# Sixteen-head attention: five kinds of step cut into halves of 256 columns, the key sums given to GpSimd, one scatter moved

## The chip, the core and the metric

The kernel runs on one core of one Trainium2 chip. The metric is the time on the device of one execution in microseconds (us), the median of several runs. TensorE (PE) multiplies matrices into PSUM, VectorE (DVE) and ScalarE (ACT) work on PSUM and SBUF, GpSimd (POOL) on SBUF alone, SyncE (SP) issues DMAs. PEld in the tables is TensorE's loading of weights.

## The reference

Input x is 8 sequences of 512 rows of 128 numbers. Two layers follow one another; the change touches the second one's expert layer, which has an attention with 16 heads inside.

```python
x = x + L0_attn(layernorm(x))        # one head, gaussian mask on the scores
x = x + L0_ffn(layernorm(x))         # 16 experts, 256 places each
x = x + L1_attn(layernorm(x))        # one head
x = x + L1_ffn(layernorm(x))         # below

# L1_ffn(src): 16 heads of 8 columns, 4 experts
q, k, v = [(src @ W + b).reshape(B, T, 16, 8) for W, b in ((Wq, bq), (Wk, bk), (Wv, bv))]
probs = softmax(einsum('bqhd,bkhd->bhqk', q, k) * 8 ** -0.5)
attn = einsum('bhqk,bkhd->bqhd', probs, v).reshape(B, T, 128) @ Wo + bo
x = layer_norm(src + attn, ln1_g, ln1_b)
keys = (x @ router_w + router_b)[..., 0]
expert = remainder(floor(keys).astype(int32), 4)
ff = the chosen expert: relu(x @ W1[e] + b1[e]) @ W2[e] + b2[e]
return layer_norm(x + ff, ln2_g, ln2_b)
```

## The kernel before

The program is a row of stages: the first attention, its expert layer, the second attention, the sixteen heads, and the last expert layer. Each engine has its own function for a stage (`heads_pe`, `heads_act`, `heads_dve`, `heads_pool`, `heads_sp`), and works through it in the order in which it is written. Engines meet at semaphores alone.

In the heads stage the 16 heads of a batch (one of 8 sequences) are taken as 4 groups of 4. The function `units(u)` is the order of the work, shared by TensorE, ScalarE and VectorE: for each of 256 steps u it lists the units done in that step. There are 32 steps in a batch, 8 in a group; in the tables below (g, i) is group and step in the group, so (0, 5) is step 5 of a batch and (1, 4) step 12. The units are:

- `S`: two score products (L893), queries along the partitions, for two heads. VectorE takes the row maxima of both in one instruction (L1058) and puts them negated into `mrow`. Step u issues the `S` that lies 11 steps ahead (`LEAD`).
- `q2`: turns the maxima of a group by four transposing products and adds the queries (L969, L971); ScalarE copies the sum to `qs2` (L1025). One for each group, in its predecessor's step 6. So the product of the next unit comes out with the maximum already taken off.
- `T`: the scores again with keys along the partitions (L904), two in each step; ScalarE takes the exponential (L1010).
- mixing: the exponentials times the values (L918), four products of 256 columns after each step (`halves`). After 16 of them ScalarE copies the sums (`pair_out`, L1034) in step 2 or 18.
- for the next batch: `xT` turns the normalised rows (L937, copy L1012), `Q` and `K` (L940, copies with bias L1015, L1018), `V` (L945, L1023). GpSimd then splits queries and keys into fp16 parts (`split`, L1214, L1216), and SP issues 24 DMAs that spread them over the partitions (`spread_pieces`, L1281). The first `S` of the next batch, in step 21, waits for all of them.
- for the batch before: `BT` (transposes, two halves; VectorE divides by the sums, L1072, L1073), `AT` (L982, L1027), `WO` (the out product, L986; VectorE adds it to the rows and takes mean and variance, L1078 to L1088).
- `RK`, at the end of batches 2, 4, 6 and 7 and after all: ranks of the rows of one round within their expert (L953 to L958), placed by VectorE (`place`). Before it, in step 29, VectorE has chosen the experts from the keys (`choose`, L1100).

Units that ScalarE empties (`T`, `xT`, `Q`, `K`, `V`, `q2`, `AT`) take turns through three PSUM banks: a product waits until the third unit before it has been copied out (`ring_t`). The others (`S`, `BT`, `WO`, `RK`) go through two pairs of banks (`ring_s`) that VectorE empties. TensorE's program order holds for both.

GpSimd, per batch b: split of batch b+1, `normalised` rows of b+2, in b = 3, 5, 7 the scatter of a round's rows to their expert (`dispatch`, L1247, by indirect DMA), then `norm1` of batch b-1: the layer norm's rows and the product of each row with the router's weights (L1238), into `dots`. ScalarE sums these products in step 27 (`key_sums`, L1039), four instructions. After batch 7 GpSimd does the last two rounds and the last deviation (L1221, L1222).

## Time and profile before

| | us |
|---|---|
| median of 3 runs | 888.17 (885.52 to 888.6) |
| the profiled execution | 887.89 |
| its span, first to last instruction | 886.1 |
| TensorE, VectorE, ScalarE, GpSimd busy in the span | 719.1, 590.2, 509.6, 365.2 |
| heads stage, first maximum to the last copy of the out product | 372 to 745 |
| row maxima L1058, 256 of them | 299.0 busy, 13% of the chain that ended last |
| exponentials L1010, 512 of them | 266.7 busy |
| mixing L918 and exponent products L904 | 160.3 and 134.6 busy |

Busy time is time in which an engine had an instruction at work; a group's idle time before it, and who ended it, tells who was late. In a timeline a row joins neighbouring instructions of one kind (x8 is eight of them), begins with its start and its length in us, and ends with the idle time before it where there was some. Lengths of neighbours overlap a little, so that costs are best read from one start to the next. The mean granted clock of TensorE is 0.929 of full speed.

### The profile page before, as it was taken

What the parts mean: (1) busy time and instruction counts of PE and PEld (TensorE: products, weight loads), DVE (VectorE), ACT (ScalarE), POOL (GpSimd) and SP (SyncE); (2) the same over time, 40 slices, a digit from 0 to 9 for tenths busy, and PEclk for the clock granted to TensorE, in tenths of its full rate; (3) what the DMA queues carried; (4) which work ended last, traced back from release to release, by engine and by line L of the source; (5) the groups of instructions that cost most, each with busy time, mean ns of one, the idle gap of its engine ahead of it and who ended that gap; (6) DMA issues with size and microseconds to landing.
All of it is one profiled execution on the core that took longest, in us unless ns stands there. A gap on an engine that the chain in (4) does not pass through costs nothing.

```text
span 886.1 us, 16108 instructions
## 1 busy us (share of the span) xinstructions
PE 719.1 (81%) x5778; PEld 416.9 (47%) x5778; DVE 590.2 (67%) x1337; ACT 509.6 (58%) x1109; POOL 365.2 (41%) x398
## 2 busy tenths in 40 slices
PE   2999987399659999289999999999999895297860
PEld 1566666289627777123333333333333332186760
DVE  2467877233246665379898989898989984255662
ACT  1454553033125555049888888988898884165540
POOL 5165686400187545520333336232713232235654
PEclk9999999599869999659999999999999999599995
DMA  4997000168310000200000002000201000556630
GB/s 153 354 421 304 13 16 21 44 164 229 106 34 24 10 6 1 36 8 30 14 24 14 25 10 76 9 30 5 81 7 33 32 19 25 179 166 186 203 104 23
DMA packets 39008, 71.70 MB, mean 81 GB/s; under 512 B 5638, under 2 KB 29183, under 8 KB 36369
## 3 DMA queue, kind: packets, MB, share of 16 engines
q1 hardware_dynamic: 33504, 59.40, 20.1%
q0 software_dynamic: 4800, 9.82, 3.5%
q10 hardware_dynamic: 624, 1.45, 0.6%
q8 instruction: 46, 0.75, 0.4%
q14 instruction: 34, 0.27, 0.1%
HBM read 33.82 MB, written 31.68 MB: 74 GB/s over the span
## 4 chain that ended last, share of the span: by engine, by line
PE 49%; DVE 19%; issue 9%; ACT 8%; DMA 6%; POOL 6%; ACTq 1%; POOLq 0%; SPq 0%; DVEq 0%
DVE mrow L1058 13%; PE psum L918 7%; PE psum L341 7%; PE psum L364 6%; ACT shared L1010 5%; PE psum L904 4%; DMA out<-yo,ids 4%; PE psum L317 3%; PE psum L733 3%; PE psum L745 3%; POOL out L1453 3%; PE psum L351 2%; PE psum L331 2%; PE psum L940 1%; PE psum L893 1%
## 5 line engine op out<-in xcount | busy, mean ns | idle before, releaser
L1058 DVE TENSOR_REDUCE mrow<-psum 128x2 f16<-128x1024 f32 x256 | 299.0, 1223 | 39.5 <-PE psum L893 36.5
L1010 ACT ACTIVATE shared<-psum 128x512 f32<-128x512 f32 x512 | 266.7, 604 | 32.6 <-PE psum L904 27.8
L918 PE MATMUL psum<-shared,vh 128*32 128x256 f32 x2048 | 160.3, 391 | 0.0
L904 PE MATMUL psum<-qs,ks 32*128 32x512 f16 x512 | 134.6, 389 | 4.0 <-ACT shared L1010 3.6
L893 PE MATMUL psum<-ks,qs 32*128 32x512 f16 x512 | 101.6, 398 | 21.7 <-DMA ks<-khi 13.4
L904 PEld LDWEIGHTS psum<-qs,ks 32*128 32x128 f16 x512 | 39.8, 91 | 122.1 <-ACT shared L1010 82.8
L444 ACT ACTIVATE pr<-psum,nmax 128x512 f32<-128x512 f32 x64 | 43.9, 686 | 85.0 <-DVE nmax L550 84.3
L1214 POOL CAST qhi<-qT 128x512 f16<-128x512 f32 x8 | 4.9, 609 | 164.1 <-ACT qT L1015 152.1
L364 PEld LDWEIGHTS psum<-vv,pr 128*128 128x128 f32 x512 | 64.4, 192 | 15.5 <-issue 15.2
L918 PEld LDWEIGHTS psum<-shared,vh 128*32 128x32 f32 x2048 | 42.3, 108 | 58.8 <-issue 41.1
L364 PE MATMUL psum<-vv,pr 128*128 128x128 f32 x512 | 68.3, 276 | 0.0
L341 PE MATMUL psum<-kT,qT 128*128 128x512 f32 x128 | 65.8, 617 | 2.0 <-DVE kT L542 1.0
L550 DVE TENSOR_REDUCE nmax<-psum 128x1 f32<-128x512 f32 x64 | 43.9, 686 | 33.3 <-PE psum L341 33.3
L665 POOL DMA_INDIRECT x_rows<-expert_rows,slot_all x32 | 32.8, 1024 | 78.4 <-DMA expert_rows<-yo 69.8
L1247 POOL DMA_INDIRECT slots<-x_rows,slot_all x32 | 31.7, 989 | 41.7 <-DVE slot_all L1118 33.2
L1453 POOL DMA_INDIRECT out<-yo,ids x38 | 41.7, 1098 | 9.8 <-issue 9.8
L317 PE MATMUL psum<-xnT,w_all 128*128 128x512 f32 x68 | 38.0, 673 | 8.5 <-DVE x_rows L562 5.8
L451 ACT COPY pr<-psum 128x512 f32<-128x512 f32 x64 | 36.5, 589 | 9.3 <-PE psum L351 9.3
L893 PEld LDWEIGHTS psum<-ks,qs 32*128 32x128 f16 x512 | 24.0, 91 | 35.0 <-DVE mrow L1058 16.5
L351 PE MATMUL psum<-w_all,pr 128*128 128x128 f32 x256 | 39.2, 276 | 0.0
L1322 PE MATMUL psum<-exT,shared 128*128 128x256 f32 x152 | 37.9, 395 | 1.2 <-ACT exT L1352 1.2
L1361 ACT ACTIVATE pr<-psum,shared 128x256 f32<-128x256 f32 x76 | 30.6, 469 | 13.5 <-PE psum L1322 13.2
(203 smaller groups left out, 1236.3 us busy)
## 6 DMA issues: line engine op xcount, KB each, us to landing
shared<-experts SPq DMA_DIRECT2D x35, 578.0 KB, 4.2
slots<-rg SPq DMA_DIRECT2D x17, 1040.0 KB, 26.8
rg<-slots SPq DMA_DIRECT2D x19, 260.0 KB, 3.7
x_rows<-x SPq DMA_DIRECT2D x8, 256.0 KB, 2.8
slots<-rg SPq DMA_DIRECT2D x2, 1024.0 KB, 6.1
rg<-slots SPq DMA_DIRECT2D x16, 128.0 KB, 2.4
expert_rows<-yo SPq DMA_DIRECT2D x16, 128.0 KB, 4.1
qs<-qhi SPq DMA_DIRECT2D x64, 32.0 KB
```

Of the source, the lines that this page charges most:

```text
L317: nc.tensor.matmul(bank[1 + n][:, :], W(name + of), xnT[:, :], start=True, stop=True).then_inc(s[name + "_ps"], 1)
L341: nc.tensor.matmul(bank[4 + t % 2][:, :], qT[:, t * P:(t + 1) * P], kT[:, :], start=True, stop=True).then_inc(s["s_ps"], 1)
L351: ins = nc.tensor.transpose(bank[6 + t % 2][:, c * P:(c + 1) * P], pr[:, t % 2, c * P:(c + 1) * P], W("ident"))
L364: ins = nc.tensor.matmul(bank[Z_BANK[t]][:, 0:D], prT[:, t % 2, c * P:(c + 1) * P], vv[:, c, :], start=(c == 0), stop=(c == T - 1))
L444: nc.scalar.activation(pr[:, t % 2, :], bank[4 + t % 2][:, :], ACT.Exp, bias=nmax[:, t:t + 1], accum_out=rsum[:, t:t + 1]).then_inc(s["p"], 1)
L550: nc.vector.tensor_reduce(nmax[:, t:t + 1], bank[4 + t % 2][:, :], AX, ALU.max, negate=True).then_inc(s["nmax"], 1)
L893: ins = nc.tensor.matmul(bank[first + a], qs1[rows, par, g, t * P:(t + 1) * P], ks[rows, par, g, :], start=True, stop=True)
L904: nc.tensor.matmul(x, ks[rows, n // G % 2, n % G, c * P:(c + 1) * P], qs2[rows, n % 2, :], start=True, stop=True).then_inc(s["t_full"], 1)
L918: ins = nc.tensor.matmul(MIX[32 * j:32 * j + 32, part], vh[:, n // G % 2, at:at + 32], ptm[:, m % 4, j, part], start=(n % 2 == 0 and c == ...
L1010: ins = nc.scalar.activation(ptm[:, m % 4, k % 4, :], x, ACT.Exp, scale=SCALE_H)
L1058: return nc.vector.tensor_reduce(mrow[:, n % 2, t, 32 * j + 24:32 * j + 57:32], pair, AX, ALU.max, negate=True)
L1453: nc.gpsimd.indirect_dma_start(out=out, out_offset=bass.IndirectOffsetOnAxis(ap=ids[:, u % NX, t:t + 1], axis=0), in_=yo[:, u % NX, t, :], ...
```

## The change

Five kinds of unit become two of 256 columns each: `xT` in steps 0 and 1 (before: 1), `Q` in 3 and 4 (before: 3), `K` in 5 and 7 (before: 4), `V` in 17 and 20 (before: 8), `q2` in steps 2 and 6 of the group before (before: 6). `BT` moves from steps 5 and 7 to 6 and 8, the second `WO` from 14 to 15. Waits for a whole unit become waits for its half or for the second half. The key sums leave ScalarE: GpSimd adds halves of `dots` onto each other, seven additions behind L1238, each waited for. The third scatter moves behind `norm1` in batch 7.

```diff
@@ -813,10 +813,10 @@
 
             if u < 0:
                 at = [("S", (u + LEAD) // 8, (u + LEAD) % 8)]
-                if u == 4 - LEAD:
-                    at.append(("V", 0, 0))
-                if u == -2:
-                    at.append(("q2", 0, 0))
+                if u in (4 - LEAD, 5 - LEAD):
+                    at.append(("V", 0, u + LEAD - 4))
+                if u in (-5, -2):
+                    at.append(("q2", 0, (u + 5) // 3))
                 return at
...
@@ -830,16 +830,17 @@
                 at.append(("S", (u + LEAD) // 8, (u + LEAD) % 8))
             at.append(("T", n, 2 * i + 1))
             if b + 1 < B:
-                ahead = {(0, 1): "xT", (0, 3): "Q", (0, 4): "K", (1, 0): "V"}
+                ahead = {(0, 0): ("xT", 0), (0, 1): ("xT", 1), (0, 3): ("Q", 0), (0, 4): ("Q", 1), (0, 5): ("K", 0),
+                         (0, 7): ("K", 1), (2, 1): ("V", 0), (2, 4): ("V", 1)}
                 if (g, i) in ahead:
-                    at.append((ahead[g, i], b + 1, 0))
+                    at.append((ahead[g, i][0], b + 1, ahead[g, i][1]))
             if b > 0:
-                behind = {(0, 5): ("BT", 0), (0, 7): ("BT", 1), (1, 1): ("AT", 0), (1, 3): ("AT", 1),
-                          (1, 4): ("WO", 0), (1, 6): ("WO", 1)}
+                behind = {(0, 6): ("BT", 0), (1, 0): ("BT", 1), (1, 1): ("AT", 0), (1, 3): ("AT", 1),
+                          (1, 4): ("WO", 0), (1, 7): ("WO", 1)}
                 if (g, i) in behind:
                     at.append((behind[g, i][0], b - 1, behind[g, i][1]))
-            if i == 6 and n + 1 < B * G:
-                at.append(("q2", n + 1, 0))
+            if i in (2, 6) and n + 1 < B * G:
+                at.append(("q2", n + 1, i // 4))
             if u % 32 == 31 and b in ROUND_OF:
                 at.append(("RK", ROUND_OF[b], 0))
             return at
@@ -897,7 +898,7 @@
             def turned(unit):
                 _, n, k = unit
                 if k == 0:
-                    pe.wait_ge(s["t_free"], T_NO["q2", n, 0] + 1)
+                    pe.wait_ge(s["t_free"], T_NO["q2", n, 1] + 1)
...
-                        pe.wait_ge(s["t_free"], T_NO["V", n // G, 0] + 1)
+                        pe.wait_ge(s["t_free"], T_NO["V", n // G, 1] + 1)
...
 
             def do(unit):
                 kind, b, k = unit
+                part, tiles = slice(k * PAIR, (k + 1) * PAIR), (2 * k, 2 * k + 1)
...
                 if kind == "xT":
                     pe.wait_ge(s["xn"], b + 1)
-                    for t in range(T):
-                        ins = nc.tensor.transpose(x[:, t * P:(t + 1) * P], xh[:, t, :], W("ident"))
+                    for a, t in enumerate(tiles):
+                        ins = nc.tensor.transpose(x[:, a * P:(a + 1) * P], xh[:, t, :], W("ident"))
                 elif kind in ("Q", "K"):
-                    pe.wait_ge(s["t_free"], T_NO["xT", b, 0] + 1)
-                    ins = nc.tensor.matmul(x, W("qh" if kind == "Q" else "kh"), xnT[:, :], start=True, stop=True)
+                    pe.wait_ge(s["t_free"], T_NO["xT", b, k] + 1)
+                    ins = nc.tensor.matmul(x[:, 0:PAIR], W("qh" if kind == "Q" else "kh"), xnT[:, part],
+                                           start=True, stop=True)
                 elif kind == "V":
                     if b == 0:
                         pe.wait_ge(C1["xT"], B + 1)
-                    for t in range(T):
-                        ins = nc.tensor.matmul(x[:, t * D:(t + 1) * D], xnT[:, t * P:(t + 1) * P], W("vh"),
+                    for a, t in enumerate(tiles):
+                        ins = nc.tensor.matmul(x[:, a * D:(a + 1) * D], xnT[:, t * P:(t + 1) * P], W("vh"),
                                                start=True, stop=True)
...
                 elif kind == "q2":
-                    pe.wait_ge(s["s_free"], S_NO["S", b, 7] + 1)
-                    for t in range(T):
-                        nc.tensor.matmul(x[:, t * P:(t + 1) * P], mrow[:, b % 2, t, :], C("ident"),
-                                         start=(t == 0), stop=False)
-                    ins = nc.tensor.matmul(x, C("ident"), qs1[:, b // G % 2, b % G, :], start=False, stop=True)
+                    pe.wait_ge(s["s_free"], S_NO["S", b, 4 * k + 3] + 1)
+                    for a, t in enumerate(tiles):
+                        nc.tensor.matmul(x[:, a * P:(a + 1) * P], mrow[:, b % 2, t, :], C("ident"),
+                                         start=(a == 0), stop=False)
+                    ins = nc.tensor.matmul(x[:, 0:PAIR], C("ident"), qs1[:, b // G % 2, b % G, part],
+                                           start=False, stop=True)
...
+                part = slice(k * PAIR, (k + 1) * PAIR)
...
                 elif kind == "xT":
-                    ins = nc.scalar.copy(xnT[:, :], x)
+                    ins = nc.scalar.copy(xnT[:, part], x[:, 0:PAIR])
                 elif kind == "Q":
                     act.wait_ge(s["q_split"], b)
-                    ins = nc.scalar.activation(qT[:, :], x, ACT.Identity, bias=W("bqh"))
+                    ins = nc.scalar.activation(qT[:, part], x[:, 0:PAIR], ACT.Identity, bias=W("bqh"))
                 elif kind == "K":
                     act.wait_ge(s["k_split"], b)
-                    ins = nc.scalar.activation(kT[:, :], x, ACT.Identity, bias=W("bkh"))
+                    ins = nc.scalar.activation(kT[:, part], x[:, 0:PAIR], ACT.Identity, bias=W("bkh"))
                 elif kind == "V":
                     if b >= 2:
                         act.wait_ge(s["pv"], 32 * (b - 1))
-                    dst = vh[:, b % 2, VPAD:].rearrange("p (a e) -> p a e", e=32)
-                    ins = nc.scalar.copy(dst[:, :, 0:DH], x.rearrange("p (a e) -> p a e", e=DH))
+                    dst = vh[:, b % 2, VPAD:].rearrange("p (a e) -> p a e", e=32)[:, 2 * NH * k:2 * NH * (k + 1), 0:DH]
+                    ins = nc.scalar.copy(dst, x[:, 0:PAIR].rearrange("p (a e) -> p a e", e=DH))
                 elif kind == "q2":
-                    ins = nc.scalar.copy(qs2[:, b % 2, :], x)
+                    ins = nc.scalar.copy(qs2[:, b % 2, part], x[:, 0:PAIR])
...
-
-            def key_sums(b):
-                act.wait_ge(F["dot"], b + 1)
-                for i in range(T):
-                    ins = nc.scalar.activation(dots[:, i, :], dots[:, i, :], ACT.Identity,
-                                               accum_out=one["key"][:, b * T + i:b * T + i + 1])
-                ins.then_inc(F["key"], 1)
...
-                if 32 <= u < STEPS and u % 32 == 27:
-                    key_sums(u // 32 - 1)
...
                 if b >= 2:
-                    p.wait_ge(s["t_full"], T_NO["xT", b - 1, 0] + 1)
+                    p.wait_ge(s["t_full"], T_NO["xT", b - 1, 1] + 1)
...
-                        p.wait_ge(s["t_free"], T_NO[name.upper(), b, 0] + 1)
+                        p.wait_ge(s["t_free"], T_NO[name.upper(), b, 1] + 1)
...
@@ -1233,10 +1229,15 @@
                 nc.gpsimd.tensor_tensor(xw, xw, R("b1").unsqueeze(1).broadcast_to([P, T, D]), ALU.add
                                         ).then_inc(F["x1"], 1)
                 p.wait_ge(F["x1"], b + 1)
-                if b > 0:
-                    p.wait_ge(F["key"], b)
-                nc.gpsimd.tensor_tensor(dots, xw, R("rw").unsqueeze(1).broadcast_to([P, T, D]), ALU.mult
-                                        ).then_inc(F["dot"], 1)
+                lines["gpsimd"](nc.gpsimd.tensor_tensor(dots, xw, R("rw").unsqueeze(1).broadcast_to([P, T, D]), ALU.mult))
+                width = D // 2
+                while width > 1:
+                    lines["gpsimd"](nc.gpsimd.tensor_tensor(dots[:, :, 0:width], dots[:, :, 0:width],
+                                                            dots[:, :, width:2 * width], ALU.add))
+                    width //= 2
+                nc.gpsimd.tensor_tensor(one["key"][:, b * T:(b + 1) * T].unsqueeze(2), dots[:, :, 0:1], dots[:, :, 1:2],
+                                        ALU.add).then_inc(F["key"], 1)
+                p.wait_ge(F["key"], b + 1)
 
...
-                if b in (3, 5, 7):
+                if b in (3, 5):
                     dispatch((b - 3) // 2)
                 if b > 0:
                     norm1(b - 1)
+                if b == 7:
+                    dispatch(2)
             dispatch(len(ROUNDS) - 2)
             deviation1(B - 1)
             p.wait_ge(F["x1"], B)
```

## Rows read from the trace of the kernel before

**Rows 1.** Stretches, one whole batch: engines' busy us (x instructions), granted clock, DMA

```profile
447.24:491.84 44.60, 42.65 (x441) 15.92 (x440) 40.61 (x46) 39.73 (x85) 13.94 (x14) 1.00 0.06 19
```

**Rows 2.** Table of waits of VectorE, 402 to 740 us: total us, times, longest

```profile
DVE mrow L1058 <- PE psum L893: 19.2, 29, 1.8
```

**Rows 3.** Timeline of VectorE: start, length, line, operation, count, idle time before

```profile
562.33 3.49 DVE L1058 TENSOR_REDUCE mrow<-psum 128x2 f16<-128x1024 f32 x3 [0.46 <-PE psum L893]
566.03 2.36 DVE L1058 TENSOR_REDUCE mrow<-psum 128x2 f16<-128x1024 f32 x2 [0.20 <-PE psum L893]
568.64 1.23 DVE L1058 TENSOR_REDUCE mrow<-psum 128x2 f16<-128x1024 f32 x1 [0.26 <-PE psum L893]
571.69 1.23 DVE L1058 TENSOR_REDUCE mrow<-psum 128x2 f16<-128x1024 f32 x1 [1.81 <-PE psum L893]
...
573.55 2.56 DVE L1058 TENSOR_REDUCE mrow<-psum 128x2 f16<-128x1024 f32 x2
...
578.61 5.00 DVE L1058 TENSOR_REDUCE mrow<-psum 128x2 f16<-128x1024 f32 x4 [0.65 <-PE psum L893]
```

**Rows 4.** Timeline of TensorE, steps 3 to 6 of batch 4

```profile
567.12 1.13 PE L940 MATMUL psum<-xnT,w_all 128*128 128x512 f32 x2
...
571.22 0.38 PE L904 MATMUL psum<-qs,ks 32*128 32x512 f16 x1
...
571.55 0.66 PE L977 MATMUL psum<-w_all,otm 128*128 128x128 f32 x4
572.13 0.64 PE L918 MATMUL psum<-shared,vh 128*32 128x256 f32 x8
572.71 0.38 PE L904 MATMUL psum<-qs,ks 32*128 32x512 f16 x1
...
573.30 0.40 PE L969 MATMUL psum<-c_all,mrow 128*128 128x128 f16 x4
...
573.84 0.64 PE L918 MATMUL psum<-shared,vh 128*32 128x256 f32 x8
```

**Rows 5.** Timeline of ScalarE, key sums and a copy of 256 columns

```profile
557.48 0.31 ACT L1039 ACTIVATE xg<-xg 128x128 f32<-128x128 f32 x1
...
558.65 3.04 ACT L1010 ACTIVATE shared<-psum 128x512 f32<-128x512 f32 x6
...
579.54 0.38 ACT L1027 COPY atT<-psum 128x256 f32<-128x256 f32 x1
```

**Rows 6.** Timeline of GpSimd, batch 7 and the end of the stage

```profile
700.82 1.07 POOL L1247 DMA_INDIRECT slots<-x_rows,slot_all  x1 [14.68 <-DVE slot_all L1118]
702.20 0.98 POOL L1247 DMA_INDIRECT slots<-x_rows,slot_all  x1 [0.30 <-issue]
...
721.40 0.20 POOL L1221 TENSOR_TENSOR var<-mv,eps 128x4 f32<-128x4 f32 x1 [10.55 <-DVE mv L1088]
...
727.70 1.27 POOL L1238 TENSOR_TENSOR xg<-x_rows,r_all 128x512 f32<-128x512 f32 x1
...
748.12 0.20 POOL L1221 TENSOR_TENSOR var<-mv,eps 128x4 f32<-128x4 f32 x1 [2.02 <-DVE mv L1088]
```

**Rows 7.** Timeline of SP, first and last issue of one batch's 24

```profile
435.99 1.39 SPq L1281 DMA_DIRECT2D qs<-qhi  x2
...
452.41 0.67 SPq L1281 DMA_DIRECT2D ks<-khi  x1
```

**Rows 8.** Chain of waits, the landing of the spread pieces

```profile
368.50 2.98 DMA ks<-khi
```

**Rows 9.** Timeline of TensorE, the score of step 21 in batch 1

```profile
458.96 0.39 PE L893 MATMUL psum<-ks,qs 32*128 32x512 f16 x2
```

**Rows 10.** Timeline of VectorE, lead-in and batch 0

```profile
379.01 9.20 DVE L1058 TENSOR_REDUCE mrow<-psum 128x2 f16<-128x1024 f32 x8 [0.98 <-PE psum L893]
...
392.21 1.23 DVE L1058 TENSOR_REDUCE mrow<-psum 128x2 f16<-128x1024 f32 x1 [1.47 <-PE psum L893]
396.38 2.36 DVE L1058 TENSOR_REDUCE mrow<-psum 128x2 f16<-128x1024 f32 x2 [2.94 <-PE psum L893]
```

## The prediction

> **What bounds the kernel now.** I read the chain of waits on the page first: its largest entry is the vector engine's row maxima (L1058), and they lie in one stage, the sixteen heads, from 372 to 747 us. There the view by stretches shows three engines nearly full at once: in a whole batch of 44.60 us the vector engine works 40.61, TensorE 42.65 (its ends are modelled), ScalarE 39.73 [rows 1]. The vector engine has the most work that no edit can thin out: 32 maxima of 1.13 us each (three in 3.49, so (3.49 - 1.23) / 2), and the rest on top. So the stage can shrink by the time that the vector engine stands idle in it. The table of waits gives that: 19.2 us in 29 waits for the score products of L893 between 402 and 740 us, that is in batches 1 to 6, 3.2 a batch [rows 2]. The timeline shows where, in the turn from batch 3 to 4: 0.46 at step 31, 0.20 at step 2, 0.26 at step 4, 1.81 at step 5, 0.65 at step 9 [rows 3]. So the stall is one of order: TensorE issues in program order, its score product stands behind a block, and only two score pairs fit ahead.
>
> What stands in front: Q and K, 1.13 long each, in steps 3 and 4, then the first transposes of the batch before, 0.66 long and 0.58 to the next instruction [rows 4]; so I count 1.06 for Q or K, the last 0.07 lying under the next. A plain step on TensorE is 0.33 (two exponent products and a score pair) and 0.58 (mixing), 0.91 together [rows 4], against 1.13 on the vector engine and 0.98 on ScalarE (two exponentials, six in 3.04, so 0.49 apart) [rows 5]. An extra block above 0.22 puts TensorE behind.
>
> **The change part by part.**
>
> Halves of rows, Q, K in steps 0 to 7. What must be done ahead of the score of step 5, before: TensorE 5 x 0.91 + 0.58 (rows, taken as the equal transposes) + 2 x 1.06 = 7.25; vector engine 5 x 1.13 = 5.65. The excess is 1.6; 2.27 was measured (0.20 + 0.26 + 1.81), so the handing over between engines costs 0.7 beside it. After, with half of K moved to step 5 and half to step 7: TensorE 4.55 + 0.58 + 0.28 (half a q2; a whole one is 0.54 [rows 4]) + 2 x 0.55 = 6.5. ScalarE: ten exponentials 4.9, two half row copies and a half q2 at 0.28 each (the 256-wide copy lasts 0.38, 0.10 of it under its neighbour [rows 5]), two halves of Q, the mixing copy 0.49. Half a Q with bias lies between 0.28 and the length of a whole 512-wide pass, 0.59 (3.04 - 5 x 0.49); I take 0.38, near the copy. That is 7.0, so now ScalarE leads, 1.35 over the vector engine. Add 0.7 for handing over; take off what is queued for the vector engine at step 0, between nothing and one maximum (1.13), more than before because ScalarE no longer overruns (next part): I take 0.9. About 1.1 a batch stays, bounds 0.3 to 2.5. The 0.65 behind V goes: step 8 now has 0.58 of transposes where V was, and the vector engine's own work on these takes 0.73 (573.55 - 571.69 - 1.13) [rows 3], which covers it. V's halves, 0.55 each, come in steps 17 and 20, where the plain steps beside them give 0.22 back each and two queued pairs cover the rest; were that cover gone, 0.65 a batch would return, 3.9.
>
> Key sums off ScalarE: 1.17 a batch (558.65 - 557.48) [rows 5]. The vector engine's 0.46 behind them [rows 3] goes where no placing follows; after a placing (batches 2, 4, 6) TensorE waits for the vector engine anyway and nothing is won. Extra copies: eight halves more a batch, each 2 x 0.28 - 0.49 = 0.07, or about 0.18 for Q and K, 0.8 in all; ScalarE still ends 0.4 lighter.
>
> The Trainium skill ("VectorE: DVE Perf Modes", section on the TRN2 errata) speaks against halves: a fixed cost is paid by every instruction, so tiles of 512 or more are advised; its table has 172 cycles for ScalarE reading PSUM. An estimate from that page, at its 1.2 GHz, is 0.14 us for each of eight extra copies, 1.15 a batch against my 0.8, so about 2 us less gain in the sum over six batches. The trace shows that neighbours overlap by 0.10, so I keep 0.07.
>
> Sum over batches 1 to 6: 19.2 - 6 x 1.1 = 12.6 gained, bounds 4.2 to 17.4. Each pause also makes a maximum last 1.23 instead of 1.13; some 17 of 29 go: 1.7 (none to 2.9).
>
> Batch 0 and the lead-in. The vector engine waits 1.47 and 2.94 behind Q and K, and 0.98 behind V [rows 10]. Nothing in steps 0 to 9 of this batch is removed, only spread, so of 4.4 I take 3.0 (none to 4.4), and of 0.98, with two maxima of cover for two halves, 0.8.
>
> Key sums on GpSimd. Six additions on 256, 128, 64, 32, 16, 8 numbers and a last one on 4, each waited for. On 512 one such operation lasts 1.27 (the product with rw at 727.70), on 4 it lasts 0.20 (721.40) [rows 6]; a straight line between gives 0.74, 0.47, 0.33, 0.27, 0.23, 0.21, 0.20 = 2.45, with 0.08 between neighbours 3.0. Bounds: all at 0.20, 2.0; all at 1.27, 9.5. GpSimd's rows run 7.6 (721.40 to 728.97) [rows 6], so keys are ready 10.6 after the mean and variance, nine to ten steps after step 16; the choice on the vector engine is at step 29. Covered in batches 2, 4, 6, up to about 8 for the tree.
>
> Third scatter and the end. Before it ran at 700.82, eight issues of 1.28, long over when the mean came at 721.4 [rows 6]. Now it runs after the keys: 728.97 + 3.0 + 10.3 = 742.3, then the four issues of the fourth round, 5.1, so GpSimd is free at 747.4. The second half of the out product comes a step later: 748.5. It is wanted for the last deviation, at 748.12 before [rows 6], and 1.1 earlier now, for ScalarE alone paces the last steps and is 1.17 lighter. So 1.1 is won, and GpSimd gives it back with 0.4 more: I book +0.4, bounds -0.6 (a tree of 2.0) to +6.9 (of 9.5).
>
> Spread of the pieces (24 issues on SP). They begin when the queries are split, which waits for the second half, a step later but after shorter steps: 0.4 later. Before, issues ran from 435.99 to 452.41 [rows 7]; landing takes 2.98 [rows 8], so 455.4; the score of step 21 that reads them came at 458.96 [rows 9]. Room 3.6, less 0.4: 3.2 a batch, and I forecast 2.4 gained (12.6 and 1.7 over 6). It costs nothing, but little is left above. The other moves by one step (the transposes and the out product of the batch before) leave TensorE the same work, and rows of the next batch still wait for step 1 of this one; nothing is booked for them.
>
> Sum: 12.6 + 1.7 + 3.0 + 0.8 - 0.4 = 17.7. The profiled execution took 887.89 (span 886.1), 0.3 below the median 888.17, so I make no correction: 870.2. With all bounds at their ends the own range would run from 863 to 883; I put it at 863 to 878.
>
> **The rivals.**
>
> Slower: each half is one more turn through the ring of three PSUM banks between TensorE and ScalarE, 8 more on 74 a batch. If each costs a stop on the vector engine, as the overrun of ScalarE did, 0.46 [rows 3], that is 8 x 7 x 0.46 = 26 against 17.7: 896. It decides from 0.31 a turn. For: handing over already showed 0.7 in five steps. Against: where ScalarE is full its copies stand 0.49 apart with the same ring [rows 5].
>
> ScalarE stays the bound from step 0 to 8, so that the 1.81 is only dealt out over more steps: 0.46 + 0.65 on four batches, 0.65 on two, 5.7, with 1.5 in batch 0: 881. For: ScalarE at 7.0 is hardly under TensorE's old 7.25.
>
> The end pays: a tree near 9.5 makes the last deviation wait, 6.5 more: 877. For: seven short waits in a row. Against: the 0.20 of a short operation.
>
> The spread becomes the wait: with landing or splitting 2 us longer, room is 1.2 a batch, 7 over six, and 3 in batch 0: 878.
>
> **How the numbers follow.** Forecast 0.60; ScalarE as bound 0.17; the end 0.07; the spread 0.07; slower 0.09. Less than 0.5%, 4.4 us, can't be told from no change here. Faster than 883.7: the forecast nearly whole (0.59), the end and the spread 0.13, ScalarE's case 0.12, together 0.84; same 0.09; slower 0.07. Leaving out the slower case and the thin end below gives 862 to 884.
>
> **What would show it.** Right: the 1.81 at step 5 shrinks below 1.3, the one at step 9 and the 0.46 vanish, whole batches near 42 us, keys ready before step 29, GpSimd without a gap before the last deviation. Wrong: waits for L893 above 15 us in sum, or the vector engine idle behind every half; a choice that waits for GpSimd; scores of step 21 released by a DMA. It is wrong above all if the vector engine's idle time stays while its work does not change.

## The result, and the profile after

The changed kernel takes **895.38 us** (median of 4, 893.32 to 896.27) against 888.38 before beside it: ratio **1.0083 [1.0056, 1.0110]**. Measured again later it gave 897.09, ratio 1.0100 [1.0071, 1.0130]. It is slower; the forecast was 870.2.

First the view by stretches, one whole batch (step 21 to step 21), columns as in [rows 1], and a stretch of 5.5 us further on:

```profile
459.41:504.23 44.82, 42.94 (x452) 16.67 (x451) 40.68 (x47) 39.38 (x85) 16.36 (x22) 1.00 0.06 19
609.50:615.00 5.50, 5.50 (x44) 1.51 (x40) 3.94 (x8) 2.70 (x6) 0.00 (x0) 0.50 0.00 0
```

The batch has not become shorter, 44.82 where it was 44.60, with the same work on the vector engine. The table of its waits in the same stretch as [rows 2], 402 to 740 us:

```profile
DVE mrow L1054 <- PE psum L894: 26.7, 44, 1.4
```

These waits are more in sum (19.2 before) and in number (29 before), none of them as long as the 1.81. The vector engine's timeline in the turn from batch 3 to 4 and on to step 21 answers to [rows 3] (... marks rows left out):

```profile
567.82 2.57 DVE L1054 TENSOR_REDUCE mrow<-psum 128x2 f16<-128x1024 f32 x2 [0.24 <-PE psum L894]
571.64 1.23 DVE L1054 TENSOR_REDUCE mrow<-psum 128x2 f16<-128x1024 f32 x1 [1.25 <-PE psum L894]
573.16 1.23 DVE L1054 TENSOR_REDUCE mrow<-psum 128x2 f16<-128x1024 f32 x1 [0.29 <-PE psum L894]
...
576.43 1.23 DVE L1054 TENSOR_REDUCE mrow<-psum 128x2 f16<-128x1024 f32 x1 [0.19 <-PE psum L894]
...
582.27 1.23 DVE L1054 TENSOR_REDUCE mrow<-psum 128x2 f16<-128x1024 f32 x1 [0.33 <-PE psum L894]
...
596.06 4.82 DVE L1054 TENSOR_REDUCE mrow<-psum 128x2 f16<-128x1024 f32 x4 [1.36 <-PE psum L894]
```

The rows with a wait are, in order, steps 3, 5, 6, 8, 12 and 21. The 1.81 at step 5 is 1.25; the 0.46 and the 0.65 are gone. New is 1.36 at step 21, in all seven batches in which V is built (1.22 to 1.37). TensorE's timeline at that place in batch 0, and ScalarE's, show where it comes from:

```profile
411.01 0.39 PE L894 MATMUL psum<-ks,qs 32*128 32x512 f16 x2
412.00 0.39 PE L905 MATMUL psum<-qs,ks 32*128 32x512 f16 x1 [0.60 <-ACT shared L1015]
412.48 0.71 PE L948 MATMUL psum<-w_all,xnT 128*128 128x128 f32 x4
413.13 1.07 PE L919 MATMUL psum<-shared,vh 128*32 128x256 f32 x16
414.13 0.39 PE L905 MATMUL psum<-qs,ks 32*128 32x512 f16 x1
414.13 0.39 PE L894 MATMUL psum<-ks,qs 32*128 32x512 f16 x2
```

```profile
410.57 0.38 ACT L1030 CAST qs<-psum 128x256 f16<-128x256 f32 x1
410.82 0.62 ACT L1039 COPY otm<-psum 128x512 f32<-128x512 f32 x1
411.30 2.11 ACT L1015 ACTIVATE shared<-psum 128x512 f32<-128x512 f32 x4
```

Between the scores of steps 20 and 21 (411.01, 414.13) lie 3.12 us, where two maxima give 2.3 of cover. TensorE stands 0.60 for ScalarE, which has the turned maxima and the mixing copy to do, then issues V's half (0.65) and then **both** mixing halves: the row of L919 has 16 products and 1.07, not 8 and 0.64, since the function `halves` holds step 19's back to step 20. So the mixing isn't spread as evenly as the list of units ahead of the prediction has it: steps 3 and 19 have none of it, steps 4 and 20 both halves. No DMA ends this wait; TensorE issues without a gap up to the score.

The end of the stage, GpSimd and then the vector engine, beside [rows 6]:

```profile
729.12 0.20 POOL L1217 TENSOR_TENSOR var<-mv,eps 128x4 f32<-128x4 f32 x1 [35.50 <-DVE mv L1084]
...
736.78 2.58 POOL L1235 TENSOR_TENSOR xg<-xg 128x256 f32<-128x256 f32 x6
739.44 0.20 POOL L1238 TENSOR_TENSOR r_key<-xg 128x4 f32<-128x4 f32 x1
740.46 1.07 POOL L1248 DMA_INDIRECT slots<-x_rows,slot_all  x1 [0.82 <-POOL r_key L1238]
...
755.72 0.24 POOL L1217 TENSOR_TENSOR var<-mv,eps 128x4 f32<-128x4 f32 x1
```

```profile
752.82 0.38 DVE L1084 BATCH_NORM_AGGREGATE mv<-stats 128x2 f32<-128x6 f32 x4
757.17 1.14 DVE L1131 SCALAR_TENSOR_TENSOR x_rows<-x_rows,rstd,r_all 128x128 f32<-128x128 f32 x4 [2.80 <-POOL rstd L1218]
```

Twelve scatters, one every 1.28, keep GpSimd until 755.7; the last means are there at 753.2, and L1131 waits 2.80 (0.28 before).

**Where 5.40 us of span went** (886.1 to 891.5), by the first maximum of the stage, the maximum of step 5 in batches 1 and 6, and the last rows (L1135, now L1131): earlier stages -1.64 (372.27, 370.63); lead-in and batch 0 +0.06; batches 1 to 5 +5.03 (225.67, 230.70); to the last rows +4.18 (87.31, 91.49); the last stage -2.23, whose part from its first vector instruction varies by 4.2 (116.1 in the changed kernel, 120.3 in e8) between traces with that code the same. Of the 5.03, 2.2 are a fall of TensorE's clock after the second placing (the row at 609.50, granted clock 0.50): a second trace of this kernel has none there and gives 228.46, +2.8. These 2.8 are three plain batches at +0.22 and two with a placing at +1.07 (47.01, 45.94 before): the key sums' gain, measured below, shows in the plain ones alone. Of the 4.18, 2.4 go when the third scatter is put back (e1 below, which has its clock falls at the same places).

### The profile page after: what moved, and what is told of

It is laid out like the page before. It is cut to its first block, busy times and chain, and to the rows that moved or that the text cites. A ratio compares the mean times of both kernels' runs of the same rounds, so it can differ in the third digit from the quotient of the medians.

```text
span 891.5 us, 16352 instructions
## 1 busy us (share of the span) xinstructions
PE 724.2 (81%) x5838; PEld 422.3 (47%) x5838; DVE 591.8 (66%) x1337; ACT 507.8 (57%) x1114; POOL 382.6 (43%) x447
## 4 chain that ended last, share of the span: by engine, by line
PE 53%; DVE 13%; ACT 10%; issue 9%; DMA 6%; POOL 5%; ACTq 1%; POOLq 0%; SPq 0%; DVEq 0%
PE psum L919 9%; ACT shared L1015 8%; DVE mrow L1054 8%; PE psum L341 6%; PE psum L364 6%; PE psum L905 5%; DMA out<-yo,ids 4%; PE psum L317 3%; PE psum L733 3%; PE psum L745 3%; POOL out L1456 3%; PE psum L351 2%; PE psum L942 2%; PE psum L331 2%; PE psum L948 1%
## 5 line engine op out<-in xcount | busy, mean ns | idle before, releaser
L1015 ACT ACTIVATE shared<-psum 128x512 f32<-128x512 f32 x512 | 269.7, 603 | 51.9 <-PE psum L905 46.9
L919 PE MATMUL psum<-shared,vh 128*32 128x256 f32 x2048 | 162.8, 397 | 0.0
L905 PE MATMUL psum<-qs,ks 32*128 32x512 f16 x512 | 132.5, 394 | 6.7 <-ACT shared L1015 6.1
L894 PE MATMUL psum<-ks,qs 32*128 32x512 f16 x512 | 103.5, 403 | 17.2 <-DMA ks<-khi 13.6
L919 PEld LDWEIGHTS psum<-shared,vh 128*32 128x32 f32 x2048 | 42.5, 109 | 50.8 <-issue 35.5
L341 PE MATMUL psum<-kT,qT 128*128 128x512 f32 x128 | 64.0, 602 | 2.0 <-DVE kT L542 1.0
L784 DVE TENSOR_SCALAR pr<-psum,shared 128x256 f32<-128x256 f32 x32 | 14.0, 480 | 35.2 <-PE psum L733 35.2
```

The source lines that it names most:

```text
L341: nc.tensor.matmul(bank[4 + t % 2][:, :], qT[:, t * P:(t + 1) * P], kT[:, :], start=True, stop=True).then_inc(s["s_ps"], 1)
L894: ins = nc.tensor.matmul(bank[first + a], qs1[rows, par, g, t * P:(t + 1) * P], ks[rows, par, g, :], start=True, stop=True)
L905: nc.tensor.matmul(x, ks[rows, n // G % 2, n % G, c * P:(c + 1) * P], qs2[rows, n % 2, :], start=True, stop=True).then_inc(s["t_full"], 1)
L919: ins = nc.tensor.matmul(MIX[32 * j:32 * j + 32, part], vh[:, n // G % 2, at:at + 32], ptm[:, m % 4, j, part], start=(n % 2 == 0 and c == ...
L1015: ins = nc.scalar.activation(ptm[:, m % 4, k % 4, :], x, ACT.Exp, scale=SCALE_H)
```

## The experiments

The batch below is from the maximum of step 5 to the next one's, batch 1 to 2: **44.59** before, **44.82** changed. Such a length repeats between the plain batches of a trace (those without a placing at their end) within 0.02 mostly; medians carry the falls of the clock too. The diffs are abridged to the lines that decide.

**V alone, in the kernel before.**

```diff
-(1, 0): "V"
+(2, 1): "V", (2, 4): "V"     # halves
```

> The kernel before with one part of the change alone: V in halves at steps 17 and 20, not whole at step 8. Theory: the wait of 0.65 at step 9 goes and one of 1.0 to 1.4 at step 21 comes, in each batch: 2 to 5 us slower than before (0.2 to 0.6%). Rival A (the loss needs all the extra turns together, queries and keys above all): the wait at step 21 is under 0.4, and the kernel is the same or up to 4 us faster than before. Rival B (V costs nothing where it stands, the loss is the key sums on GpSimd): the same as A.

893.88, ratio 1.0062 [1.0041, 1.0083]. The vector engine at steps 21 and 23 of batch 1:

```profile
460.78 2.36 DVE L1058 TENSOR_REDUCE mrow<-psum 128x2 f16<-128x1024 f32 x2 [1.18 <-PE psum L893]
463.46 6.89 DVE L1058 TENSOR_REDUCE mrow<-psum 128x2 f16<-128x1024 f32 x6 [0.32 <-PE psum L893]
```

The 0.65 is gone; 45.30 a batch. This part alone makes the kernel slower, by 5.3. Rivals A and B fall.

**V's halves elsewhere, in the changed kernel.**

```diff
-(2, 1): ("V", 0), (2, 4): ("V", 1)
+(2, 3): ("V", 0), (2, 7): ("V", 1)
```

> The changed kernel with V's halves at steps 19 (where no mixing half stands) and 23 in place of 17 and 20 (where both halves of the mixing stand). Theory: the wait of 1.36 at step 21 falls to 0.7 or less in each of batches 0 to 6, 5 to 9 us shorter than the changed kernel (0.5 to 1.0%). Rival A (every further turn of the three-bank ring costs its handshake wherever it stands): the wait moves with V to step 20 or 24 at its size, no difference in time. Rival B (ScalarE is behind after the otm copy of step 18): the stall at step 20 stays, since the exps before it are as late, and less than 2 us are gained.

The wait falls to 0.30 and 0.38, 44.32 a batch, but the median is 895.26, ratio 1.0067 [1.0043, 1.0090]: 0.5 a batch and not the 0.7 to 1.3 that 5 to 9 us would be. Its trace has falls of the clock after the first and the second placing, the changed kernel's after the second and the third. Inconclusive by time, so the next three.

**V whole at 19; in halves both at 19; whole at 20.**

```diff
-(2, 1): ("V", 0), (2, 4): ("V", 1)
+(2, 3): ("V", whole)       # e14
+(2, 3): ("V", 0), ("V", 1) # e16
+(2, 4): ("V", whole)       # e17
```

> The changed kernel with V alone taken back to one whole pass, at step 19; the halves of the turned maxima and the late third scatter stay. Theory (e9's 43.24 a batch is 44.82 less 0.45 for the turned maxima, so V's share is 1.1): batches of 43.6 to 43.8, no wait above 0.5 at steps 20 to 22, 5 to 8 us shorter than the changed kernel (ratio to before 0.999 to 1.002). Rival (V and the turned maxima clog the ring only together): batches above 44.2.

> The changed kernel with V in its two halves, one behind the other, both at step 19. e14 (V whole at 19) has batches of 43.68, e2 (halves at 19 and 23) 44.32, the changed kernel (17 and 20) 44.82. Theory (the place decides, not the halving): 43.6 to 43.95 a batch. Rival (halving by itself costs 0.6: one more turn of the ring, 0.2 more on TensorE): 44.2 to 44.4.

> The changed kernel with V whole at step 20, where both mixing halves stand, one step behind e14's place. Theory (the place decides): the wait at step 21 is back and larger than 1.36, by up to the other half's 0.5; batches of 44.6 to 45.2 against e14's 43.68, no shorter than the changed kernel by more than 1 us. Rival (halving decides): as e14, 43.7, 8 us shorter than the changed kernel.

| V | batch | ratio to before |
|---|---|---|
| whole at 19 (e14) | 43.68 | 0.9996 [0.9975, 1.0017] |
| halves, both at 19 (e16) | 43.95 | 1.0010 [0.9994, 1.0026] |
| halves at 19, 23 (e2) | 44.32 | 1.0067 [1.0043, 1.0090] |
| whole at 20 (e17) | 44.46 | 1.0071 [1.0055, 1.0087] |
| halves at 17, 20 (changed) | 44.82 | 1.0100 [1.0071, 1.0130] beside e14 |

One step, 19 to 20, costs a whole V 0.78 a batch. The halving costs 0.27 at step 19 (e16 is at the end of its theory's range) and, with the first half at 17, 0.36 against e17. TensorE in e14, at the same place:

```profile
412.07 0.39 PE L894 MATMUL psum<-ks,qs 32*128 32x512 f16 x2
412.15 0.39 PE L905 MATMUL psum<-qs,ks 32*128 32x512 f16 x1
412.47 1.16 PE L948 MATMUL psum<-w_all,xnT 128*128 128x128 f32 x8
413.56 0.39 PE L905 MATMUL psum<-qs,ks 32*128 32x512 f16 x1
413.56 0.39 PE L894 MATMUL psum<-ks,qs 32*128 32x512 f16 x2
413.90 0.39 PE L905 MATMUL psum<-qs,ks 32*128 32x512 f16 x1
414.22 1.07 PE L919 MATMUL psum<-shared,vh 128*32 128x256 f32 x16
```

A score goes out (413.56) between V and the double mixing; with V at 20 none does, and the wait at step 21 is back (e17):

```profile
460.15 5.95 DVE L1054 TENSOR_REDUCE mrow<-psum 128x2 f16<-128x1024 f32 x5 [1.07 <-PE psum L894]
```

TensorE doesn't wait for ScalarE ahead of this V, so the double load is enough for 1.07; the 0.60 behind ScalarE is there with the halves only. e17's expectation missed the size (wait 1.07 and not above 1.36) and by 0.14 the batch; its sign held. With 897.09 for the changed kernel measured beside it, e14 is 9.8 shorter (5 to 8 expected; the batches give 7 x 1.14) and as long as before. So V in halves at 17 and 20, against V whole at 19, is worth the whole loss; against V's old place, step 8, it is 5.3 (e3).

**The turned maxima whole again.**

```diff
-if i in (2, 6) and n + 1 < B * G:    # halves
+if i == 6 and n + 1 < B * G:         # whole
```

> The changed kernel with the turned maxima whole again, one pass of 512 columns a head at steps 6, 14, 22, 30 (4 turns of the ring, 4 products and 4 copies fewer a batch). TensorE's rows: 0.64 a head as two halves, 0.54 whole, so 0.42 a batch less. Theory (TensorE's time counts): 2 to 5 us shorter than the changed kernel. Rival A (every turn of the ring costs its handing over, 0.46): 10 to 15 us shorter. Rival B (a whole pass at step 6 stands in front of a score like Q did): new waits of 0.3 or more at steps 7, 15, 23, 31, the same time or longer.

44.37 a batch, 0.45 shorter; 893.62, ratio 1.0070 [1.0055, 1.0084]. The four turns saved are worth 0.11 each, not 0.46. That is as much as TensorE's own time for them (two halves 0.65, a whole 0.54), but e5 below takes twice that time out of the same units and gains 0.04. So it isn't the products alone; what the turn and what ScalarE's copy costs was not told apart.

**Rows, queries and keys in halves, alone in the kernel before**.

```diff
-(0, 1): "xT", (0, 3): "Q", (0, 4): "K"
+(0, 0): ("xT", 0), (0, 1): ("xT", 1), (0, 3): ("Q", 0), (0, 4): ("Q", 1), (0, 5): ("K", 0), (0, 7): ("K", 1)
```

> The kernel before with one part alone: rows, queries and keys in halves at the changed kernel's steps 0, 1, 3, 4, 5, 7 (with the transposes and the out product moved as there), V whole at step 8, turned maxima whole, key sums on ScalarE. Theory (additive parts: 44.82 - 0.70 - 0.45 + 0.86 = 44.53 a batch against 44.60): the wait at step 5 is 1.25 in place of 1.81, but new ones of 0.2 to 0.3 beside it take back what it gives; the same as before within 2 us. Rival (the prediction's: this part gains 1.1 a batch): 7 us faster.

44.61 a batch; 889.08, ratio 1.0012 [0.9992, 1.0032]. At step 5 stands 1.25, and 0.17 (step 4), 0.29, 0.29, 0.34 around it:

```profile
436.16 1.23 DVE L1062 TENSOR_REDUCE mrow<-psum 128x2 f16<-128x1024 f32 x1 [1.25 <-PE psum L894]
437.69 1.23 DVE L1062 TENSOR_REDUCE mrow<-psum 128x2 f16<-128x1024 f32 x1 [0.29 <-PE psum L894]
...
441.16 1.23 DVE L1062 TENSOR_REDUCE mrow<-psum 128x2 f16<-128x1024 f32 x1 [0.29 <-PE psum L894]
442.73 0.36 DVE L1076 RECIPROCAL rch<-psum 128x32 f32<-128x32 f32 x1 [0.34 <-PE psum L980]
```

The part forecast to bring most brings nothing in a whole batch.

**Key sums on GpSimd, alone in the kernel before.**

```diff
-if 32 <= u < STEPS and u % 32 == 27:
-    key_sums(u // 32 - 1)       # ScalarE; the tree stands in norm1
```

> The kernel before with one part alone: the key sums by GpSimd's tree, the third scatter where it was. Theory: the waits of 0.46 behind ScalarE's key sums go (4 of them, 1.8 us) and choose(3) waits some 3 us less of its 8.6, which is hidden behind the copies and products of the end or brings up to 1.5: 1 to 3 us faster than before. Rival (GpSimd's trees are late for something: choose, the splits, the normalised rows): waits of DVE on L1238 in the middle of the run, the same or slower than before.

43.74 a batch where no placing follows, and 45.93 where one follows without a fall of the clock (45.94 before); 886.01, ratio 0.9970 [0.9952, 0.9988]. As expected; choose(3) waits 3.87. But with ScalarE lighter TensorE comes earlier to each placing and stands still longer there, 1.88 where it was 1.03; more on that at the end.

**The third scatter back ahead of norm1(6).**

```diff
-if b in (3, 5): ...        # and b == 7 behind norm1
+if b in (3, 5, 7): ...     # ahead of norm1
```

> The changed kernel with the third scatter put back ahead of norm1(6) on GpSimd; all else as changed. Theory (two places: V's second half at step 20, and the scatter at the end): mv(7) is not moved, GpSimd is free when it comes, so L1131 waits 0.3 us in place of 2.80, and the run is about 2.5 us (0.3%) shorter than the changed kernel, with the waits at steps 5 and 21 as they are (1.25 and 1.36). Rival (the whole loss is the longer turns of the ring and the end costs nothing): no difference. Rival (the scatter delays norm1(6) and so the key sums, and choose(3) waits longer): choose(3)'s wait of 5.06 grows to 10 and the end comes as late as in the changed kernel.

The vector engine's row at the end:

```profile
756.94 1.14 DVE L1131 SCALAR_TENSOR_TENSOR x_rows<-x_rows,rstd,r_all 128x128 f32<-128x128 f32 x4 [0.28 <-POOL rstd L1218]
```

The wait went as expected and choose(3)'s 5.01 did not grow. From step 5 of batch 6 to the last rows it takes 89.09, 91.49 in the changed kernel, so the trace shows 2.4 of the 2.5 expected; the median, 895.29, ratio 1.0062 [1.0037, 1.0087], can't show so little.

**What bounds a batch: TensorE lighter, vector engine lighter.**

```diff
-ins = nc.tensor.matmul(x[:, 0:PAIR], C("ident"), qs1[...], ...)    # e5
-pair = psum[...].rearrange("p (a n) -> p a n", a=2)
+pair = psum[...].rearrange("p (a n) -> p a n", a=2)[:, :, 0:384]     # e6
```

> The changed kernel with TensorE's product L974 left out (the queries' own part of the turned maxima isn't added, so the output differs); nothing else moves. In a batch this takes 8 products and 1.62 us of 42.95 off TensorE, which the trace shows with 1.87 us idle in a batch of 44.82; the vector engine's work (40.7) is the same. Theory (TensorE's program order is the bound of a batch, the waits of the vector engine are its shadow): 1.0 to 1.6 us a batch, 8 to 13 us shorter than the changed kernel. Rival (the vector engine bounds the stage, TensorE is late only at single steps, 2 to 5 and 20): under 0.6 a batch, less than 4 us.

> The changed kernel with the row maxima over 384 of each 512 columns (a quarter of the scores is left out of the maximum, so the output differs). That takes about 0.26 us off each maximum of 1.13, some 8 us of 40.7 a batch off the vector engine. Theory (TensorE is the bound): the batch goes from 44.82 to no less than TensorE's 42.95, at most 1.9 a batch, 15 us in all, 5 to 15 shorter than the changed kernel. Rival (the vector engine bounds the stage and its idle time is what can be won): 5 or more a batch, 40 us or more shorter.

The view by stretches, a plain batch of e5 and one of e6:

```profile
436.75:481.53 44.78, 42.82 (x441) 16.11 (x442) 40.49 (x47) 39.62 (x85) 16.11 (x21) 1.00 0.06 19
```

```profile
614.97:659.31 44.34, 42.68 (x449) 16.65 (x450) 33.67 (x46) 39.23 (x85) 24.30 (x29) 1.00 0.13 43
```

Seven us off the vector engine shorten a plain batch by 0.48 and the whole kernel by some 10 against the changed one, within the theory's 5 to 15 (884.73, ratio 0.9967 [0.9954, 0.9979]): by the traces 2.3 in batch 0, 6.5 in batches 1 to 5, of which 2.2 are the clock's fall that it doesn't have and 1.4 the three plain ones, and 3.8 from there to the last rows. The rival's 40 isn't there: the idle time is no store to draw from. But my theory fell too. Without L974 TensorE goes from L972 to the mixing in 0.22, not 0.33, first the changed kernel, then e5:

```profile
448.25 0.28 PE L972 MATMUL psum<-c_all,mrow 128*128 128x128 f16 x2
448.37 0.27 PE L974 MATMUL psum<-qs,c_all 128*128 128x256 f16 x1
448.58 0.42 PE L919 MATMUL psum<-shared,vh 128*32 128x256 f32 x4
...
450.01 0.28 PE L972 MATMUL psum<-c_all,mrow 128*128 128x128 f16 x2
450.23 0.42 PE L919 MATMUL psum<-shared,vh 128*32 128x256 f32 x4
```

Eight times that is 0.9 a batch, and not the expected 1.62; it gives 0.04 (900.34; the output differs, and from the last rows to the end it takes 140.5, 134.3 to 138.8 in the other traces, so only its heads are compared). TensorE's busy sum falls by 0.12 only (42.94, 42.82), so it is no fixed amount of work. Neither engine's sum is the bound; nearly full engines wait for one another in a fixed order. ScalarE was lightened only in one place, by the key sums' 1.17, which gave 0.85 (e4); whether it is the bound in more than single steps was not tried.

**Order alone, on e4: K to 5, V whole to 19; then K to 7; then, on e8, the placing a step later.** The transposes of the batch before move too, from 5 and 7 to 7 and 8 in e8 and to 5 and 9 in e11.

```diff
-(0, 4): "K", (1, 0): "V"   # e4
+(0, 5): "K", (2, 3): "V"   # e8
+(0, 7): "K", (2, 3): "V"   # e11
-if u % 32 == 31 and b in ROUND_OF:       # e8
+if u % 32 == 0 and b - 1 in ROUND_OF:    # e10
```

> The kernel before with the key sums on GpSimd (as in e4_before_keys_gpsimd), everything whole, and three moves: K from step 4 (where both mixing halves stand) to 5, V from step 8 to 19 (where no mixing half stands), the first transposes of the batch before from 5 and 7 to 7 and 8. No turn and no product is added. Theory (what helps is order without more products on TensorE): the waits of 1.81 and 0.65 shrink by 1.0 together, 0.5 to 1.5 a batch, so 3 to 9 us shorter than e4, 877 to 883. Rival (TensorE has no idle time to give, the wait only moves): within 2 us of e4. Rival (V at 19 stalls step 21 as its half at 20 did): 3 to 6 us longer than e4.

> e8 with K at step 7 in place of 5, the transposes of the batch before at 5 and 9 in place of 7 and 8, and the first copy of these turned at 8 in place of 9. Theory (two passes of 1.06 near the double mixing of step 4 stall, further apart each has cover): the waits of 0.50, 0.72 and 0.21 at steps 4 to 6 fall to 0.8 together, 0.3 to 0.6 a batch, 2 to 4 us shorter than e8. Rival (K two steps later makes the pieces late for the score of step 21: a DMA ends the wait there): the same as e8 or longer.

> e8 with the placing product RK (TensorE and vector engine) of rounds 0 to 2 one step later, at step 0 of the next batch, behind that step's exponent products and score. In e8 and e4 TensorE stands still for 1.88 us ahead of it at 514, 603 (1.03 in the kernel before), and after one of these its granted clock was 0.5 for some 4 us. Theory (the standstill lets the clock fall): it is cut into two below 1.3 us, no granted clock below 1 between 500 and 720, 1 to 3 us shorter than e8. Rival (the clock falls for another reason, or the one step costs the placing as much): the same as e8 within 1 us, a stretch at 0.5 still there.

Both e8 and e11 beat the two kernels. e8: 43.02 a batch, 881.28, ratio **0.9931 [0.9906, 0.9955]**, the gain expected. e11: 42.92, 880.64, **0.9917 [0.9904, 0.9930]**; only 0.10 a batch where 0.3 to 0.6 was expected, the 0.72 stays. e10: 43.02, 883.53, 0.9953 [0.9939, 0.9967], no shorter than e8: the standstill was cut to 0.99 and 0.74, and the clock fell all the same:

```profile
516.00:522.00 6.00, 6.00 (x50) 1.90 (x50) 4.19 (x8) 3.10 (x6) 0.00 (x0) 0.50 0.00 0
```

**The change with V whole at 19, turned maxima whole and the scatter back; then Q's second half off step 4.**

```diff
+(2, 3): ("V", whole); q2 whole at i == 6; if b in (3, 5, 7)    # e9
-(0, 4): ("Q", 1), (0, 5): ("K", 0), (0, 7): ("K", 1)
+(0, 5): ("Q", 1), (0, 7): ("K", 0), (1, 0): ("K", 1)           # e13, on e9
```

> The changed kernel with three parts taken back: V whole (at step 19), the turned maxima whole at steps 6, 14, 22, 30, the third scatter ahead of norm1(6). What stays of the change are the halves of rows, queries and keys and the key sums on GpSimd. Theory (the parts add up: V's halves +0.70 a batch from e3, the halves of the turned maxima +0.45 from e7): batches of 43.5 to 43.9 us in place of 44.82, 884 to 888, so 8 to 11 shorter than the changed kernel. Rival (the halves of rows, queries and keys are the loss, V and the maxima only shift it): 891 or more, batches above 44.4.

> e9 with the halves of Q at steps 3 and 5 (the second off step 4, where both mixing halves stand), those of K at 7 and 8, and the transposes, their copies and the out product of the batch before at 9 to 13 and 15. No product and no turn is added. Theory (a unit put on a step with both mixing halves is what makes the wait; step 5 is the same case as step 21): the wait of 1.25 at step 5 falls below 0.6 and no other grows by more than 0.3, batches of 42.6 to 43.0 in place of 43.24, 1.5 to 4 us shorter than e9. Rival (ScalarE's four queries and copies of steps 2 to 4 make it): the wait stays above 1.0 or moves on whole.

e9: 43.23 a batch, 879.96, ratio **0.9938 [0.9915, 0.9960]**, better than expected: the parts add up (44.82 - 0.45 - 1.14 = 43.23). e13, which moves the transposes and the out product of the batch before as well, one to three steps on: 43.69, 887.51, 0.9994 [0.9976, 1.0012], a miss. The vector engine's timeline from step 5 on:

```profile
435.37 1.23 DVE L1053 TENSOR_REDUCE mrow<-psum 128x2 f16<-128x1024 f32 x1 [0.58 <-PE psum L894]
436.89 1.23 DVE L1053 TENSOR_REDUCE mrow<-psum 128x2 f16<-128x1024 f32 x1 [0.29 <-PE psum L894]
438.41 1.23 DVE L1053 TENSOR_REDUCE mrow<-psum 128x2 f16<-128x1024 f32 x1 [0.29 <-PE psum L894]
440.13 1.23 DVE L1053 TENSOR_REDUCE mrow<-psum 128x2 f16<-128x1024 f32 x1 [0.49 <-PE psum L894]
441.65 1.23 DVE L1053 TENSOR_REDUCE mrow<-psum 128x2 f16<-128x1024 f32 x1 [0.29 <-PE psum L894]
```

1.25 became 0.58, 0.29, 0.29, 0.49, 0.29: dealt out, not removed. V at step 20 stands alone among steps with cover; from step 3 to 9 nearly every step has a unit, and there moving them moved the waits.

**The changed kernel once more.**

> The changed kernel itself, beside the other two. Waits of 1.36 at step 21 and 1.25 at step 5 and batches of 44.82 and 47.0, as in its first trace; 2.80 ahead of L1131. Open is whether the clock falls after the same rounds as there (only after the second, by 2.2 us) or after others; if it falls after another number of them, that part of the loss belongs to the execution and not to the change. Ratio to before 1.005 to 1.011.

897.09, 1.0100 [1.0071, 1.0130]. Batches and waits as in the first trace (L1131 waits 2.04). The clock doesn't fall after the first and second placing, but after the third; in the first trace it fell after the second and third: where it falls belongs to the execution.

## Why the prediction was wrong

Forecast was 18 shorter; it is 7 longer. By the traces, batches 1 to 6 were booked at 14.3 shorter (12.6 and 1.7), and 1 to 5 alone are 5.0 longer, 2.8 without the clock's fall. Batch 0 and the lead-in were booked at 3.8 shorter and are 0.1 longer. The end was booked at 0.4 longer; with batches 6 and 7 it is 4.2.

**The bound.** "So the stage can shrink by the time that the vector engine stands idle in it" failed as a premise. e6 shows it: with 7.0 us of the vector engine's work gone, 0.48 of a plain batch comes back, and the idle time grows from 4.1 to 10.7. Batches "near 42 us" did not come; the best order that the runs found has 42.92. TensorE's 42.65 of 44.60 in the same row [rows 1] looks like the reason, but isn't a sum that must be paid; e8, with as many products, has 41.87:

```profile
434.27:477.29 43.02, 41.87 (x441) 15.74 (x442) 40.46 (x46) 38.58 (x77) 16.03 (x22) 1.00 0.06 20
```

What sets a whole batch's length stays open; the runs show what single steps cost.

**V, the step that failed.** "V's halves ... come in steps 17 and 20, where the plain steps beside them give 0.22 back each": step 20 isn't plain, it carries both mixing halves, 1.0 us, as the code of `halves` says. Booked was the 0.65 gone; it went, and 1.36 came, twice the 0.65 that the prediction set as the worst case: +0.71 a batch in e3, where the forecast had a gain. e14 against e17 shows the place as the cause: 0.78 a batch for one step.

**Halves of rows, Q, K.** The wait at step 5 was forecast at 1.1 and is 1.25. But it was set against all 3.2 of a batch; beside it now stand 0.24, 0.29, 0.19 and 0.33, and e12 measures 0.02 a batch for the part. A half was priced on TensorE as half of a whole, and costs more from start to start: Q, K or V 0.63 to 0.64 (0.55 booked), rows 0.37 (0.29), turned maxima 0.33 (0.28), which makes 6.9 up to step 5 and not 6.5. The turned maxima's halves were booked within that one sum only; four groups' worth is 0.45 a batch (e7). The 1.7 booked for fewer pauses had the wrong sign: 17 of 29 were to go, and there are 44.

**Batch 0.** Of 3.8 booked nothing was left: from the first maximum to step 5 of batch 1 it is 64.35, 64.29 before. Some came: the halves of rows, Q and K alone give 62.93 (e12; e4, with this batch's units as before, has 63.54, so 0.6 to 1.4). Step 21 has its 1.37 here too and takes it back.

**Key sums.** Right: the 0.46 went, the tree takes 2.86 (forecast 3.0), choices within the batches do not wait for it, and where a placing follows nothing is won. e4 gives 0.85 a batch where none follows, more than 0.46: the 0.20 at step 2 behind it goes too, and 0.20 of the vector engine's busy time, as fewer maxima follow a pause.

**The end.** GpSimd's chain was right: 26.6 from the means to the last deviation, 26.0 forecast. The last means were the mis-sized term, 24.1 after those of batch 6 (26.6 before, 25.6 forecast): 2.80 of wait and not 0.4 to pay, inside the bounds. Why the means came 1.5 sooner than booked wasn't looked for.

**The spread** was right: from the last issue (452.60) to the score of step 21 (458.95) it is 6.35, 0.2 less than before, with 0.4 forecast. The 2.4 of room that a shorter batch would have taken was not tried, since none came.

Of the rivals, the slower one had the time (896) by luck: it priced each turn at 0.46, and e7 gives 0.11, e16 0.27 for V. ScalarE's case, that the 1.81 is only dealt out, is what e12 shows for steps 0 to 8, and ScalarE has a part at step 20 as well, the 0.60 ahead of V. Two of the signs named for being wrong came: waits above 15 (26.7), and idle time that stays while the work does (4.1 a batch, 4.0 before).

## What to carry to other kernels

Where several engines are each nine tenths full, a wait's length is not what its removal brings, and a busy share does not say which engine to relieve: take work off one engine at a time and see. Before placing a unit on a step, read what that step already holds in the code that lays out the order; the hole (step 19) and the double load (step 20) lay side by side and differ by 0.78 us a batch. Halving a pass cost 0.11 (turned maxima) to 0.27 (V at step 19) here, so it has to buy cover that a better place doesn't give for nothing.

## What was not expected of the hardware

TensorE's granted clock fell from its upper level (2.4 GHz) to half (1.2 GHz) at placings, for some 3 to 7 us. The longer falls cost about 2.2 us (49.23 and 47.01 in the changed kernel's two traces), the shorter about 1.2 (47.72 and 46.56 in e7). In 14 traces in which TensorE had stood still 1.70 to 1.88 us ahead of the placing, the mean over the 16 to 18 us around it is below 1 after 29 of 42; in the four with 0.87 to 1.03 (before, e3, e6, e12) after 1 of 12. So part of what the lighter ScalarE gives is taken back here. It is no rule of that length alone: at the second placing the changed kernel has 1.82 with a fall and 1.81 without, and e10 has one at each of its three placings, after 0.99 and 0.74. What decides it stays open.
